# Group norm of a recurrent layer: the inverse root as one power on GpSimd

## Time and profile before

| | |
|---|---|
| time, median of 3 runs | 3694.68 us (3679.83 to 3704.4) |
| profiled execution | 3689.06 us, span 3687.3 us |
| PE busy | 3021.2 us, 82% |
| DVE busy | 1800.9 us, 49% |
| ACT busy | 1312.0 us, 36% |
| POOL busy | 923.6 us, 25% |
| mean granted TensorE clock | 0.9 |

### The profile page before, as it was taken

The page is one execution under the profiler, slowest core; times in us unless marked ns, Lnnn a source line. Parts: engine busy times, 40 slices in busy tenths (PEclk is TensorE's granted clock), DMA queues, the critical chain, the costliest instruction groups (busy, mean ns, idle before and its releaser), DMA issues. The chain is left out here.

```text
span 3687.3 us, 60454 instructions
## 1 busy us (share of the span) xinstructions
PE 3021.2 (82%) x20288; PEld 2139.6 (58%) x20289; DVE 1800.9 (49%) x3160; ACT 1312.0 (36%) x2160; POOL 923.6 (25%) x997
## 2 busy tenths in 40 slices
PE   7789565588989758788799987899997764899997
PEld 4566254366666533347566654566664332799997
DVE  3243433478888655873455546344445655111111
ACT  2145222245445325751244332333333100343342
POOL 0010144456566310000222211200000540233332
PEclk9889677789999869999799997999998877899999
DMA  1000144100000000000000000000000011766666
GB/s 55 31 1 0 56 144 139 35 2 2 2 2 2 1 26 0 0 0 14 1 0 0 0 0 12 6 9 9 11 9 26 0 53 70 234 179 183 184 176 157
DMA packets 67705, 168.68 MB, mean 46 GB/s; under 512 B 11107, under 2 KB 42454, under 8 KB 57243
## 3 DMA queue, kind: packets, MB, share of 16 engines
q1 hardware_dynamic: 50301, 138.16, 11.2%
q0 software_dynamic: 17280, 28.85, 4.2%
HBM read 137.02 MB, written 34.06 MB: 46 GB/s over the span
## 5 line engine op out<-in xcount | busy, mean ns | idle before, releaser
L779 DVE SCALAR_TENSOR_TENSOR h<-f2ex_y_ps,f_sel,h 125x256 f32 x512 | 212.4, 477 | 288.2 <-PE f2ex_y_ps L737 287.9
L1295 PE MATMUL f3ex_hid_ps<-f3ex_xT,f3ex_w_now 128*128 128x128 f32 x2240 | 266.9, 278 | 17.1 <-DMA f3ex_w<-in_f_w_dram 16.5
L1295 PEld LDWEIGHTS f3ex_hid_ps<-f3ex_xT,f3ex_w_now 128*128 128x128 f32 x2240 | 266.3, 195 | 21.2 <-issue 17.7
L1307 PE MATMUL f3ex_y_ps<-f3ex_w,f3ex_hidT 128*128 x1120 | 253.2, 379 | 0.0
L725 PE MATMUL f2ex_hid_ps<-f_xT,f2ex_w 128*128 x512 | 227.0, 586 | 9.0 <-DMA f2ex_w<-in_f_w_dram 9.0
L737 PE MATMUL f2ex_y_ps<-f2ex_w,f2ex_hid 128*125 128x256 f32 x1024 | 231.5, 379 | 0.0
L737 PEld LDWEIGHTS f2ex_y_ps<-f2ex_w,f2ex_hid 128*125 128x125 f32 x1024 | 191.9, 187 | 55.0 <-ACT f2ex_hid L762 29.2
L1307 PEld LDWEIGHTS f3ex_y_ps<-f3ex_w,f3ex_hidT 128*128 128x128 f32 x1120 | 207.4, 190 | 25.3
L1379 ACT ACTIVATE f3ex_hidT<-f3ex_hid_ps,f_b 128x128 f32<-128x128 f32 x560 | 156.3, 375 | 172.5 <-PE f3ex_hid_ps L1295 172.1
L3265 DVE COPY_PREDICATED m_a<-m_inside,m_a_ps 128x1024 f32<-128x1024 int32 x128 | 193.8, 1578 | 37.2 <-PE m_a_ps L3044 37.2
L1273 POOL DMA_INDIRECT f_y_rows<-f3ex_y,f_target x70 | 111.0, 1586 | 331.7 <-DVE f3ex_y L1354 328.8
(11 more groups left out here) (580 smaller groups left out, 6386.6 us busy)
## 6 DMA issues: line engine op xcount, KB each, us to landing
f3ex_w_now<-in_f_w_dram SPq DMA_DIRECT2D x70, 1024.0 KB, 5.3
f0ex_w_now<-in_f_w_dram SPq DMA_DIRECT2D x40, 256.0 KB, 3.1
f3ex_w<-in_f_w_dram SPq DMA_DIRECT2D x1, 8192.0 KB, 28.3
f2ex_w<-in_f_w_dram SPq DMA_DIRECT2D x32, 128.0 KB, 2.1
f_x_rows<-f0p_keep SPq DMA_DIRECT2D x1, 4000.0 KB
m1ln_got<-f_y_rows SPq DMA_DIRECT2D x8, 500.0 KB
f_y_rows<-h SPq DMA_DIRECT2D x1, 4000.0 KB
f_x_rows<-f3p_keep SPq DMA_DIRECT2D x1, 4000.0 KB
```

The source lines that it names most:

```text
L779: ins = nc.vector.scalar_tensor_tensor(out=mine, in0=y, scalar=weight, in1=mine, op0=ALU.mult, op1=ALU.add)
L1295: ins = nc.tensor.matmul(hid_ps[at % 2][m // PER][:, m % PER, :], w1_now[:, at % W1_DEEP, k * F + m * P:k * F + (m + 1) * P], xT[:, at % 2 ...
L1307: ins = nc.tensor.matmul(y_ps[s][:], hidT[:, s, m, :], w2_sb[:, ds(e, 1), m * C:(m + 1) * C].rearrange("p a f -> p (a f)"), start=(m == 0) ...
```

```diff
+        power = L.sb("power", [P, 1])
+        rate_ready = L.sem("rate_ready")
...
+                G.memset(power[:], -0.5)
...
+                def rates(b):
+
+                    pool.wait_ge(std_ready, b)
+                    G.tensor_tensor(square[:], square[:], power[:].unsqueeze(2).broadcast_to([P, KC, SEQ]), ALU.pow).then_inc(rate_ready, 1)
...
+                        if n == 3 and b > 0:
+                            rates(b)
+                        if not last:
                             if n == 4:
                                 multiply_spans(b + 1, 1 - s)
...
                 over_turns(turn)
+                rates(SEQS)
...
-                    A.activation(square[:], side[0][:, :, 0:SEQ], ACT.Sqrt, bias=gn_eps[:]).then_inc(std_ready, 1)
+                    A.activation(square[:], side[0][:, :, 0:SEQ], ACT.Identity, bias=gn_eps[:]).then_inc(std_ready, 1)
...
-                def inverse(b):
-                    dve.wait_ge(std_ready, b)
-                    st.then(V.reciprocal(square[:], square[:]))
...
                 def scale(b, s):
 
+                    dve.wait_ge(rate_ready, b)
                     st.then(V.tensor_tensor(y[:], y[:], square[:], ALU.mult))
...
-                        if n == 3 and b > 0:
-                            inverse(b)
...
-                inverse(SEQS)
                 scale(SEQS, 1)
```

## The result

The kernel with the power takes 4949.43 us (median of 4 runs, 4941.28 to 4954.98), the kernel before in the same comparison 3693.86 us: a ratio of 1.34, 95% interval 1.3351 to 1.345. That is 1255.6 us more, and it is slower as predicted.

What follows compares the result with a forecast made beforehand. GpSimd's in-order chain, lengthened by a 98 us power, was taken to bound each turn: 15 x (98 - 2.35) = 1435 us plus 93 us in the tail, 3695 + 1528 = 5223, say 5220 us; range 4050 to 5700 us.

Steps and rivals of the forecast that it cites:

- The power as the term that decides: GpSimd's power over 128x500, mid-turn: 500 x 0.194 + 1.07 = 98 us, most of the 777 ns excess being arithmetic per column.
- 1228 ns as the largest mean of the powers of 4 columns before: Upper case for the power's length: scaled from 1228 ns it would take 126 us, the kernel nearing 5670 us.
- The power's length is added to every turn: GpSimd's in-order chain, between level 3's additions and level 4's growth: about T minus 2.35 us lengthens every turn.
- The 2.35 us of idle time that the power would fill: GpSimd's only idle time there, 1.11 us before L2829 and 1.24 us before L2817, taken off the power each turn.
- The last, exposed stretch: The last, exposed tail: 98 - 3.27 - 1.28 = 93 us more, the reciprocal and ScalarE's root table load taken off.
- VectorE's reciprocal, hidden: VectorE's chain in mid-turn: the saving from removing its 3.27 us reciprocal is hidden behind the longer GpSimd chain.
- The other outcome, a cheap power and about 1 us gained a turn: Rival: 777 ns all fixed start, power 1.85 us within idle time, kernel 3680 us; chances 0.06 within 1%, 0.03 faster.

## Why the prediction was right, and where it was off

**The main cause** is the price of a power on GpSimd: 80.04 us for 128x500, about 160 ns a column, once in each turn, that is for each of the sixteen sequences, on the engine that every level of the layer waits for. That is 1280.7 us of busy time in a kernel that grew by 1255.6 us. With a product in its place, and everything else of the change kept, the instruction took 1.02 us and the kernel 3714.5 us against 3697.7; with the power over half the columns it took 40.18 us and the kernel 4313.2 us.

**The power as the term that decides: right in kind, too large in size.** The prediction took the 777 ns by which a power of 4 columns exceeds a small product as arithmetic alone, 194 ns a column, and came to 98 us for the power and a total of 5223 us. Measured are 80.04 us. The step that was off is the start: the prediction allowed the power no more start than the 230 ns of a product of 8 columns, but a ladder of powers from 1 to 500 columns, run with no other engine at work, gives 1007 ns at 4 columns and 80242 ns at 500, which is 159.7 ns for each column and a start of about 0.37 us. One width in a trace can't part start from slope. The 18 us too many in each of 16 powers make 287 us. With 80.04 us in the same sum, 15 x (80.04 - 2.35) + (80.04 - 3.27 - 1.28) = 1241 us, it gives 4936 us, some 14 us below the measured 4949.43; most of that is idle time lost again, told below.

The prediction also named 1228 ns as the largest mean of the powers of 4 columns before. One line of the same trace, in another layer norm, has a mean of 1688 ns. With no other engine at work that width took 1007 ns; no run shows what lengthens it beside other engines, and the power over 500 columns took between 80.03 and 80.06 us each of the sixteen times.

**The power's length is added to every turn, since GpSimd works in order and has little idle time there: right.** The mean turn grew from 34.7 to 113.2 us, by 78.5 us for a power of 80.04. From half to all of the columns, an instruction longer by 39.86 us lengthened a turn by 39.8.

**The 2.35 us of idle time that the power would fill: filled, and a third of it lost again.** Both waits vanished, which would leave 77.7 us a turn; measured are 78.5. TensorE, without work for 72 us in each turn, came back at a granted clock of 0.50, and GpSimd's wait for its first pairs of the next turn grew from 41.3 to 54.1 us over the sixteen turns, 0.8 us each. The prediction had no term for this. It is about 12 us of the 14.

**The last, exposed stretch: right but for one small term.** From the last start of ScalarE's step before the power to the end of the layer it is 10.8 us before and 87.6 after, 76.8 more. The prediction took off a table load of 1.28 us there, but the root before loaded its table 15 times for 16 roots and not the last time; 80.04 - 3.27 alone is 76.8.

**VectorE's reciprocal, hidden: right for the kernel as it is.** VectorE waited 1220.0 us for the power. With a product in its place and the root kept, leaving the reciprocal out gave a ratio of 0.998 (0.9963 to 0.9997), about 7 us in the whole kernel, the extra product included.

**The other outcome, a cheap power and about 1 us gained a turn: both halves wrong.** The prediction named a power of 1.85 us and a kernel of 3680 us as the strongest way to the faster side. With a product of 1.02 us in its place the kernel was not faster but 0.49% slower (0.24 to 0.73%), 3714.5 against 3697.7 us. The error lies in reading the root's table load as time simply removed. ScalarE before loaded for the Silu, for the root and for the tanh, and the Exp of the decays needed no load in 14 of 16 turns. Without the root, where ScalarE only adds epsilon, the tanh needed none after the Silu, and a load of 1283 ns came at the Exp in every turn, right ahead of the decays that GpSimd waits for; that wait grew from 20.3 to 38.3 us. TensorE then idled longer ahead of its last pairs (3.88 us for 3.20 in the turns shown), its granted clock over a turn was 0.91 where it was 1.00 or 0.95, and GpSimd's wait for the next turn's first pairs grew from 41.3 to 61.1 us. With the root put back beside the product these waits were 20.3 and 42.0 us and the kernel took 3685 us against 3692.6. That the longer idle brought the lower clock is read from the traces; no run parts it from the load. With the power in place this load is hidden: GpSimd waited only 3.0 us there. The Trainium skill, "ScalarE: Activation LUTs", section "Table sets: the hidden batching unit", has tanh in the set of exp as well as in the set of sigmoid. The loads agree for exp: behind a tanh that had loaded its set the Exp needed no load, and behind a tanh that needed no load after the Silu it did. Of the sigmoid's set no run here shows anything.

**The place in the list** is not the cause. With the power taken one level later the kernel took 5018.8 us, 69 us more, as GpSimd's waits for ScalarE's decays and for VectorE's products grew by 35.3 and 44.6 us. With the product at the power's own place the kernel was within 17 us of before.

## What to carry to other kernels

An operation that a trace shows at one small width only has an unknown split between start and price by the column: measure it at a second width before it is put on a wide tile, above all on an engine whose work every stage waits for. Taking a function out of ScalarE's list moves table loads as well as removing them; look at which function pays the next load and who waits for it.

## What the runs showed of the hardware that was not expected

- The power on GpSimd is a straight line of 159.7 ns a column from 4 to 500 columns, with no gain from a longer run and no dependence on the two bases and two exponents tried. It is about 65 times a product of the same size on GpSimd (80242 against 1236 ns). The Trainium skill, "GPSIMD Engine Reference", section "Engine selection", puts elementwise additions, maxima and products on VectorE, because GpSimd is about half as fast at operations with two inputs. The products here are near that: with the product in the power's place GpSimd took 1.02 us for 128x500 and VectorE's product of the same size 0.67 us. No power was run on VectorE, but 80 us is far from both.
- Fewer table loads on ScalarE can be slower than more: 32 loads in the layer (16 + 16) against 47 (16 + 15 + 14 + 2), and 17 us lost with the cheap product in the power's place.
- After 72 us without a matmul TensorE worked through the next 13.6 us at a granted clock of 0.50, and its PE busy time in a turn rose from 30.64 to 35.14 us for the same matmuls; GpSimd's list was held up by 0.8 us a turn on average. Before, the turns already came at two clocks: 1.00 with TensorE busy for 30.6 us, or 0.95 with 32.2 us for the same matmuls.
